# One 1616-column exponential for a unit's second head pair

### What is the reference?

```python
h = jnp.concatenate([tok(x), txt], axis=1)              # 32 x 807 x 192
qkv = (layernorm(h) @ qkv_w.T + qkv_b)                   # 12 heads of 16
attn = jnp.einsum('bhnd,bhmd->bhnm', q, k) * scale
attn = jax.nn.softmax(attn, axis=-1)
h = h + jnp.einsum('bhnm,bhmd->bhnd', attn, v) ... @ proj_w.T + proj_b
h = h + soft_moe(layernorm(h))
```

### Which lines change?

The exponentials of the second pair (`pair == 1`) become one instruction over both halves. It waits for the unit's fourth `s_filled`, where the first half's exponential waited for the third. `exp_done` counts three a unit instead of four. The scores of a next first pair wait, for both halves, for that one instruction; those of a second pair wait for the first pair's halves as before.

```diff
-    s_filled=84, exp_done=84, pv_done=42,
+    s_filled=84, exp_done=63, pv_done=42,
...
                 for hf in range(2):
-                    pe.wait_ge(sem["exp_done"], upto("exp_done", b, 4 * unit + 2 * pair + hf - 1))
+                    if pair == 1 or hf == 0:
+                        pe.wait_ge(sem["exp_done"], upto("exp_done", b, 3 * unit + (1 + hf if pair == 1 else 0)))
...
-                pe.wait_ge(sem["exp_done"], upto("exp_done", b, 4 * unit + 4))
+                pe.wait_ge(sem["exp_done"], upto("exp_done", b, 3 * unit + 3))
...
             def exps(b, unit, pair):
+                if pair == 1:
+                    act.wait_ge(sem["s_filled"], upto("s_filled", b, 4 * unit + 4))
+                    nc.scalar.activation(probs[0:m, (b + unit) % 2, 2:4].rearrange("p r (f n) -> p r f n", f=2),
+                                         ps_s[0:m, :, :, 0:HF].rearrange("p f r n -> p r f n"), ACT.Exp)\
+                        .then_inc(sem["exp_done"], 1)
+                    return
                 for hf in range(2):
-                    n = 4 * unit + 2 * pair + hf
+                    n = 4 * unit + hf
```

More of the change, by code:

```diff
@@ L50 @@
     hi_ready=6, parts_ready=6, parts_written_0=16, parts_written_1=16, parts_written_2=16,
-    group_loaded_0=192, group_loaded_1=192, group_loaded_2=192, s_filled=84, exp_done=84, pv_done=42,
+    group_loaded_0=192, group_loaded_1=192, group_loaded_2=192, s_filled=84, exp_done=63, pv_done=42,
     o_copied=6, o_bcast=6, o_guess=6, o_chain=7, o_ready=3,
@@ L536, in maxima @@
                         else:
-                            pe.wait_ge(sem["exp_done"], upto("exp_done", a - 1, 84))
+                            pe.wait_ge(sem["exp_done"], upto("exp_done", a - 1, 63))
                         for hf in range(2):
```

### Where does the old version spend its time?

One profiled execution on the slowest core, in us unless ns is written; L12 is line 12 of the kernel. 1 busy time (PEld: TensorE's weight loads), 2 busy tenths in 40 slices (PEclk: granted clock), 3 DMA queues, 4 the chain that ended last, 5 costly groups with the idle time before them and its releaser, 6 DMA issues.

```text
span 3588.6 us, 61573 instructions
## 1 busy us (share of the span) xinstructions
PE 3287.6 (92%) x24456; PEld 1781.2 (50%) x24456; DVE 1753.7 (49%) x5418; ACT 2427.6 (68%) x3233; POOL 233.2 (6%) x325
## 2 busy tenths in 40 slices
PE   4999999999999999999999999999999999999985
PEld 3455555555545455545555545555455455545533
DVE  3244555554545544555554545544545454555534
ACT  0676677676677776676776777776676776676772
POOL 0000000000000000000000000000000000000000
PEclk7999999999999999999999999999999999999996
DMA  2333243333233223233333233323243333243220
GB/s 73 85 74 80 64 91 78 70 64 86 67 91 79 70 62 90 64 91 77 70 71 83 64 91 81 70 69 81 63 91 80 69 68 83 64 91 77 56 49 15
DMA packets 115390, 264.04 MB, mean 74 GB/s; under 512 B 24235, under 2 KB 53305, under 8 KB 115093
## 3 DMA queue, kind: packets, MB, share of 16 engines
q1 hardware_dynamic: 115092, 260.01, 31.9%
HBM read 160.60 MB, written 99.26 MB: 72 GB/s over the span
## 4 chain that ended last, share of the span: by engine, by line
PE 73%; DVE 15%; issue 5%; ACT 5%; DMA 0%; DVEq 0%; POOL 0%; SPq 0%; POOLq 0%; ACTq 0%
PE ps_o L518 21%; PE ps_s L502 16%; PE ps_a L414 8%; PE ps_c L433 5%; PE ps_a L391 4%; PE ps_a L421 4%; PE ps_a L397 3%; ACT probs L601 3%; PE ps_c L486 3%; PE ps_a L393 2%; PE ps_a L395 2%; PE ps_c L440 1%; DVE den L849 1%; PE ps_a L407 1%; DVE den L859 1%
## 5 line engine op out<-in xcount | busy, mean ns | idle before, releaser
L601 ACT ACTIVATE probs<-ps_s 115x808 f32<-115x808 f32 (+1 forms) x2688 | 2111.9, 841 | 731.1 <-PE ps_s L502 730.4
L518 PE MATMUL ps_o<-probs,v 115*17 115x404 f32 (+1 forms) x10752 | 1075.5, 515 | 3.2 <-ACT probs L601 1.5
L502 PE MATMUL ps_s<-Qs,Ks 48*115 48x404 f32 (+1 forms) x5376 | 873.8, 398 | 49.0 <-ACT probs L601 48.8
L502 PEld LDWEIGHTS ps_s<-Qs,Ks 48*115 48x115 f32 (+1 forms) x5376 | 392.4, 177 | 706.9 <-ACT probs L601 516.2
L518 PEld LDWEIGHTS ps_o<-probs,v 115*17 115x17 f32 (+1 forms) x10752 | 243.5, 97 | 515.6 <-issue 470.0
L414 PE MATMUL ps_a<-xnT,w_qk_sb 96*128 96x404 f32 x768 | 321.6, 543 | 5.8 <-DVE parts L734 4.1
L722 DVE TENSOR_TENSOR h<-ps_a,pos_sb 108x192 f32<-108x192 f32 (+1 forms) x224 | 78.5, 350 | 502.0 <-PE ps_a L397 493.8
L618 ACT ACTIVATE parts<-ps_a,b_qk_sb 128x404 fp32r<-128x404 f32 x192 | 114.7, 597 | 276.6 <-PE ps_a L414 275.1
L734 DVE SCALAR_TENSOR_TENSOR parts<-ps_a,b_qk_sb,parts 128x404 fp32r<-128x404 f32 x192 | 122.6, 639 | 316.7 <-ACT parts L618 316.7
L391 PE MATMUL ps_a<-w_conv_sb,xa_sb 128*108 128x192 f32 (+1 forms) x896 | 198.7, 345 | 35.7 <-DVE h L722 24.5
L433 PE MATMUL ps_c<-w_p_sb,oT 128*117 128x192 f32 x896 | 179.7, 342 | 51.6 <-DVE oT L870 49.0
(11 more groups left out here) (135 smaller groups left out, 3070.7 us busy)
## 6 DMA issues: line engine op xcount, KB each, us to landing
scr_parts<-parts SPq DMA_DIRECT2D x96, 808.0 KB, 3.3
Qs<-scr_parts SPq DMA_DIRECT2D x576, 101.0 KB, 3.7
Ks<-scr_parts SPq DMA_DIRECT2D x576, 101.0 KB, 5.0
xa_sb<-in_x SPq DMA_DIRECT2D x32, 756.0 KB, 4.6
out<-y SPq DMA_DIRECT2D x32, 486.0 KB
xb_sb<-in_x SPq DMA_DIRECT2D x64, 189.0 KB, 5.2
out<-y SPq DMA_DIRECT2D x32, 60.8 KB
h<-in_txt SPq DMA_DIRECT2D x32, 31.5 KB
```

The lines of the kernel that those rows point to most:

```text
L502: last = mm(ps_s[0:m, hf, r, 0:HF], Ks[64 * r:64 * r + kr, buf, pair, TS * tile:TS * tile + m], Qs[64 * r:64 * r + kr, buf, pair, hf * HF: ...
L518: last = mm(ps_o[32 * j:32 * j + HD + 1, hf, 0:HF], v[0:m, b % 2, tile, 4 * g + j], probs[0:m, (b + unit) % 2, j, hf * HF:hf * HF + HF], s ...
L601: nc.scalar.activation(probs[0:m, (b + unit) % 2, 2 * pair:2 * pair + 2, hf * HF:hf * HF + HF], ps_s[0:m, hf, :, 0:HF], ACT.Exp).then_inc( ...
```

### What were the times without the change?

| | |
|---|---|
| median of 3 runs | 3593.68 us (3586.16 to 3598.04) |
| the profiled execution | 3590.42 us |
| its span | 3588.6 us |
| its mean granted TensorE clock | 0.964 of full speed |
| TensorE matmuls (PE) busy | 3287.6 us, 92% |
| ScalarE (ACT) busy | 2427.6 us, 68%; its exponentials of scores (L601) 2111.9 us |
| VectorE (DVE) busy | 1753.7 us, 49% |
| chain that ended last | PE 73%, DVE 15%, issue 5%, ACT 5% |

### What happened to the run time?

Change in run time: +3.2%.

The changed kernel takes 3706.8 us (median of 6 runs, 3700.49 to 3708.24) against 3591.95 us (median of 6, 3586.16 to 3598.43): a ratio of 1.0317, 95% interval 1.0301 to 1.0333. The forecast was 3608 us, 3590 to 3626. It had the side right and 16 of some 115 us.

What follows compares the result with a forecast made beforehand. The prediction took TensorE to set the pace, with ScalarE's saving buying nothing. Three TensorE waits, 0.18 + 0.13 + 0.13 = 0.44 us an image, times 32 images add 14 us, giving 3608 us, range 3590 to 3626.

Steps and rivals of the forecast that it cites:

- That TensorE sets the pace and ScalarE's saving buys nothing: Whole kernel: TensorE matmuls busy 92% of the span, ScalarE 68%; one ScalarE instruction fewer a unit saves nothing by itself.
- The size of the merged exponential: Second pair's exponential on ScalarE, 1616 columns: 1.42 us, taken between 1.33 and 1.49; two separate ones cost 1.58 us.
- The three waits in a steady image: Next first pair's scores after short fills (2.05, 2.10, 2.10 us): TensorE waits 0.18, 0.13 and 0.13 us for the merged exponential.
- The sum is ... 0.44 us an image, times 32 images 14 us.: Whole kernel: the three TensorE waits, 0.18 + 0.13 + 0.13 us, make 0.44 us an image, 14 us over 32 images.
- all other waits for ScalarE stay as they are: Second pair's scores: the remaining waits for ScalarE are theirs, for first-pair exponentials, and do not change.
- The rival named for a not slower end: Merged exponential takes 1.33 us; waits shrink to 0.09 + 0.04 + 0.04 us, 5 us in all; 3599 us; within 0.3%: chance 0.35.

### Why was the prediction right on the side and wrong in size?

**Main cause.** Most of the 115 us comes from TensorE's clock, which falls to half (1.2 instead of 2.4 GHz) in every steady image instead of about every second one, and for longer in the last images. Directly, the change adds only 0.41 us to a steady image, 13 us in all, and some 11 us of waits in the first and the last images together. Half-clock time in the profiled execution rose from 261 to 472 us. In the steady images of both kernels it follows a 2.6 us wait of TensorE for the experts' hidden layer, once an image. With VectorE's chain behind that wait cut short, no steady image of either kernel fell to half clock, and the two stood 29 us apart (3490.8 and 3461.9 us) instead of 115.

**That TensorE sets the pace and ScalarE's saving buys nothing: right.** ScalarE was busy 28 us less, and the kernel got slower.

**The size of the merged exponential: too small.** The prediction took 1.42 us between bounds of 1.33 and 1.49; it takes 1.52. That did not move its end: at the place worked out, the exponential also started 0.11 us earlier than forecast, and it ended 2.18 us after the scores began, where 2.19 was forecast. Both slopes were too flat. The first was read from instructions that differ in more than their length (404 columns with a bias operand, 808 without). The Trainium skill, page "ScalarE: Activation LUTs", section "What ACT_TABLE_LOAD costs", states 0.833 ns a column and 186 ns fixed without such an operand, which as an estimate gives 1.53 us for 1616 columns and 0.86 for 808; the trace agrees within 3% (1517 and 841 ns).

**The three waits in a steady image: the places right, the sum in part by luck.** The prediction said that TensorE would wait where its work between two sets of scores is too short for the longer exponential, at three places in an image, by 0.18, 0.13 and 0.13 us. The trace shows 0.27, 0.14 and 0.14, the last one given back in the next interval, where a copy on ScalarE had been the limit before. The first is larger because TensorE went on 0.14 us after the exponential's end, and not 0.04 (0.05 in most waits of the kernel before). The two errors nearly cancel: the sum is 0.41 us against 0.44. With these three units back in halves and the other 18 merged, the steady images took 3010.7 us against 3012.5 before the change, and the kernel 3614.65 us (ratio 1.0049, 1.0021 to 1.0076).

**The step that failed: "The sum is ... 0.44 us an image, times 32 images 14 us."** It has no term for the clock: it took TensorE's rate as given, and so put at nothing what turned out to be most of the cost. It also took every image for a steady one. In the first and the last images, where shorter fills occur, TensorE waited some 11 us more for exponentials (at one such fill 1.08 us, in place of 0.23 and 0.29), so that its sentence that all other waits for ScalarE stay as they are does not hold there. The profile before already had what spoke against this: a mean clock of 0.964, the same 16 matmuls at 1.55 us in one image and 2.89 in the next, and, for the same work, periods of mostly 105.97 and 109.07 us in turn. A clock that falls in some images and not in others is a term of the sum that a small shift can move. Adding 0.41 us of matmuls to the kernel before, with nothing merged and no new wait, cost 75 us (3670.6 us). Of the span's 118 us, 13 are the waits of the steady kind, some 11 the waits at both ends, and 71 the clock in 28 steady images. The last 23 or so weren't taken apart; they lie in the last two periods, where the half-clock time rose from 63 to 137 us.

The Trainium skill, page "TensorE: Matmul & The Clock Gate", section "HAM oscillation — how this bites in real kernels", describes a kernel in which the clock falls after each recurring wait of TensorE and its matmuls then start slow. The trace agrees on the place (in the steady images of both kernels each half-clock stretch begins between 0.2 us before and 1.9 us after the end of the 2.6 us wait), and shows that it need not happen each time.

**The rival named for a not slower end** (an exponential of 1.33 us, 3599 us) has no support: it took 1.52 us.

**What stays open.** What decides in which image the clock falls, and for how long, and what lets it fall more in the last images. Cutting the 2.6 us wait also made an image 2.7 us shorter; that the missing wait kept the clock up is argued from the place where the half-clock stretches begin, and not shown by a run of its own. Adding 0.2 and 0.4 us of matmuls an image to the changed kernel gave 3733.7 and 3752.3 us, 20 and 38 us more for 6 and 13 us of work; I had expected both to come out below the changed kernel.

### What carries over to other kernels?

Before summing small waits, look whether the granted clock is the same in every pass of the loop. Where it falls in some passes only, after a recurring wait of TensorE, a change of a few tenths of a microsecond a pass can cost or give several times its own size, and a forecast needs a wide range on the slow side. The lever is then that wait: cutting it took about 130 us off the kernel before (with part of the computation left out), of which 83 are the wait itself. And a merged instruction over two buffers gives neither back before its end: where the next user comes soon after, the merge is a wait. Look for such places in the first and the last passes too, and not only in a steady one.

### What did the runs show of the hardware?

- With one wait of TensorE of 2.6 us in 106 us, and all others in an image 1.4 us or less, the clock fell to half around that wait's end in some or in all images, for 3 to 14 us. With the wait gone no steady image had any half clock. A half-clock stretch of 10.2 us cost 4.3 to 4.8 us.
- Images of nearly the same work settle into patterns of their own: mostly none and 6.8 us at half clock in turn (kernel before), 10.2 us in nearly every image (changed kernel, and the kernel before with 0.41 us more work). The changed kernel with 0.41 us more work changed its pattern within one execution, to 13.6 us in every image after eight milder ones.
- Merging two 808-column exponentials (1.58 us as a pair) into one of 1616 (1.52 us) saves 0.06 us of ScalarE's time.
- TensorE went on 0.05 us after the end of the exponential it waited for in most places, and 0.14 us after it at the short fill that recurs in every image of the changed kernel.
